# One kernel, one change: the once normalised rows are made from x by columns in later steps instead of in the first stage

## Chip, cores, metric

One Trainium2 chip, all 8 cores. Each core computes half the positions (1024 of 2048) of one of the four batch elements. The metric is the device time of the slowest core, in microseconds (us). The median before is 2211.39 us (3 runs, 2209.4 to 2213.63). "DVE" is the vector engine, "ACT" the scalar engine, "POOL" GpSimd, "PE" the matrix engine, "SP" the engine that only starts DMAs here.

## What is computed

A transformer block whose attention and feed-forward run side by side on the same normalised input:

```python
x = L0_attn_X                        # (4, 2048, 2048) float32
xn = _layernorm(x, axis=-1)          # normalised once
# attention: normalises xn once more, QKV, rope on half of each head, softmax, W_out
Xn = (xn - mu) * rsqrt(var + 1e-5) * ln_w + ln_b
qkv = einsum('bsd,df->bsf', Xn, W_in)
out = einsum('bsd,df->bsf', ctx, W_out) + xn
# feed-forward: 8-bit weights, scale per row
g = einsum('bsh,ih->bsi', xn, Wg);  u = einsum('bsh,ih->bsi', xn, Wu)
ffn = einsum('bsi,hi->bsh', silu(g) * u, Wd)
return x + (out) + ffn
```

So three things are made from x: the twice normalised rows `Xn` (projections), the once normalised rows `xn` (feed-forward), and the sum x + xn, which is added at the end (residual).

## The kernel before

Every large product is done with seven block products instead of eight (Strassen-Winograd form), so each operand exists as seven tiles, the given quarters and sums of them, numbered 1, 2, 6, 5, 7, 3, 4 in the order of use (`ORDER`). A *step* `s` of the projection stage is one block of output columns; it is 14 *slots* `x`, one matmul unit (8 matmuls of 128x512) each: products 1, 2, 6, 5, 7, 3, 4 for g = 0 and g = 1. A unit's number is u = 14s + x. Steps 0 to 3 make Q, 4 and 5 V, 6 to 9 K, 10 and 11 V, 12 and 13 K, 14 and 15 V, 16 and 17 K, 18 and 19 V. After that come the gate/up stage with attention beside it (448 units), the output projection and the down projection.

Nothing is scheduled at run time. Every engine walks the same list of slots and does at each one what a table or a condition on (s, x) says, in that order, so an instruction that waits holds up all that stands behind it on its engine.

**First stage.** SP starts the loads of row tiles `xt` 0 to 7 (1 MB each), the constants, and the rope tables `cos`, `sin` (1 MB each). DVE takes the statistics of a row tile (`stats_vector`, L1060, four BATCH_NORM_STATS and one aggregate), ACT makes scale and bias (`scale_scalar`), and ACT (`row_scalar`, tiles 0, 2, 4, 6) or POOL (`row_pool`, L1773, tiles 1, 3, 5, 7) normalises the row in place. PE transposes it in "chunks": `chunk_tensor` (L740), 4 transposes of 128x128 to one bank; chunks 0 to 15 cover row tiles 0 to 3, chunks 16 to 31 tiles 4 to 7. ACT evicts each chunk to the operand tile `X` with ln_w and ln_b (`chunk_scalar`, L1569). Then DVE reads the same bank again and multiplies it by `ri` (`rows_vector`, L1073): that takes the second normalisation off and leaves the once normalised rows in `xnst`. Three banks take turns, and a bank is free when both have read it. SP stores `xnst` to `xns` in DRAM (`spill_x`, L415, five stores, 4 MB). `ri` is made by ACT (`back_scalar`: Exp, L1556) and transposed by PE (`half_tensor`, L719).

PE does chunks 0 to 15, then units 0 to 3 of step 0, then `half_tensor(1)` and chunks 16 to 31, then the rest of step 0. `X` tiles of the products 5, 6, 7, 4 are made by DVE in `sum_rows`; in the first stage it waits for `xnst` stores too, since `xnst` 0 and 1 lie where those tiles go. The weights of parts 0 and 1 are loaded by POOL (`load_w`, L1787, 4 loads a part, float32 in DRAM, float16 in SBUF) between its row tiles; POOL and DVE make their sums (`sum_pool`, L1798, L1802; `sum_weights`, L1106, L1112). In `proj_pool` the load of part 2 waits for the stores of `xnst` 2 and 3, which lie in its buffer. `PREP` names the parts that POOL loads at slot 0 of a step: one part in steps 0 to 4, 6, 7, 8, 10, 12, 14, 16, two in steps 9, 13, 17.

Row tiles 8 to 15 are loaded later, get their statistics at `STATS_AT` in steps 0 to 3 and are transposed beside the units of steps 2 to 4 (`LATE_T`).

**Residual.** In steps 5 to 19, every 6 units (`XR`), DVE takes a tile of x by columns (128x512, loaded by SP from `xtp` to one of four buffers `xs`, 12 units ahead, `XLOAD`), multiplies it by the row 1 + rstd and adds the row -mean*rstd (`rest_vector`, L1169, L1171; both rows stand in banks 6 and 7, `wide_scalar`, `wide_tensor`), and SP stores it to `xres` three units later (`XSTORE`). 32 tiles. In step 18 `load_rows` loads `xns` for the gate stage.

Around it, in a step with rope (Q and K), each half of a result goes DVE `final_vector` (L1188), PE `turn_tensor` (L840), DVE `turn_vector` (L1205, L1209) with POOL's `turn_pool` (L1853) beside it, then ACT squares (L1641, L1642), POOL `square_pool` (L1858), PE `norm_tensor` (L847), DVE `norm_vector` (L1216); `norm_tensor` i of step s - 1 waits until DVE has read the one before it. SP stores each result (`store_o`, L513).

## Time and profile before

| | |
|---|---|
| median of 3 runs | 2211.39 us |
| profiled execution, span of the slowest core | 2226.3 us |
| spans of the 8 cores | 2197.9 to 2226.3 us |
| PE busy | 2100.7 us, 94% |
| DVE busy | 1713.9 us, 77% |
| ACT busy | 1029.7 us, 46% |
| POOL busy | 1115.4 us, 50% |
| chain that ended last | PE 75%, DVE 11%, issue 7%, DMA 4% |

The profile is one execution; its span is the time from the first to the last instruction of the slowest core (core 0). In lists of instructions in order of time, the columns are start and duration (of the whole group, where several are merged), engine, line, operation, output<-input, shape and count, and in brackets how long the engine had idled before it and what released it. A line with SPq or POOL and DMA_DIRECT2D is the issue of a DMA, not its transfer.

### The profile page before, as it was taken

What the parts mean: (1) busy time and instruction counts of PE and PEld (TensorE: products, weight loads), DVE (VectorE), ACT (ScalarE), POOL (GpSimd) and SP (SyncE); (2) the same over time, 40 slices, a digit from 0 to 9 for tenths busy, and PEclk for the clock granted to TensorE, in tenths of its full rate; (3) what the DMA queues carried; (4) which work ended last, traced back from release to release, by engine and by line L of the source; (5) the groups of instructions that cost most, each with busy time, mean ns of one, the idle gap of its engine ahead of it and who ended that gap; (6) DMA issues with size and microseconds to landing.
All of it is one profiled execution on the core that took longest, in us unless ns stands there. A gap on an engine that the chain in (4) does not pass through costs nothing.

```text
span 2226.3 us, 37551 instructions; the slowest of 8 cores (2197.9 to 2226.3 us)
## 1 busy us (share of the span) xinstructions
PE 2100.7 (94%) x10280; PEld 1047.9 (47%) x10426; DVE 1713.9 (77%) x1992; ACT 1029.7 (46%) x1553; POOL 1115.4 (50%) x658
## 2 busy tenths in 40 slices
PE   3589999999999999999999999999999999999998
PEld 2334754666574444444444444444444444444443
DVE  5575536536547799988978999888888659999996
ACT  6245513222224555555555555555552026566663
POOL 2265326535323555555555555545553416666665
PEclk8797889999999999999999999999999999999999
DMA  9655245546684465663334333423227843545454
GB/s 267 185 105 112 70 97 126 131 96 150 115 225 145 110 170 138 156 146 108 110 125 139 119 111 122 135 91 128 98 95 221 258 140 115 161 142 173 161 179 189
DMA packets 135463, 315.13 MB, mean 142 GB/s; under 512 B 12768, under 2 KB 78432, under 8 KB 123488
## 3 DMA queue, kind: packets, MB, share of 16 engines
q1 hardware_dynamic: 121056, 279.15, 38.7%
q0 software_dynamic: 14208, 33.56, 10.8%
q8 instruction: 96, 1.57, 0.3%
q14 instruction: 103, 0.84, 0.1%
HBM read 270.72 MB, written 83.89 MB: 159 GB/s over the span
## 4 chain that ended last, share of the span: by engine, by line
PE 75%; DVE 11%; issue 7%; DMA 4%; ACT 1%; DVEq 0%; SPq 0%; POOL 0%; ACTq 0%; POOLq 0%
PE bank L889 27%; PE bank L1007 15%; PE bank L793 12%; PE bank L787 8%; PE bank L959 4%; PE bank L907 4%; PE bank L928 3%; DMA xns<-xnst 1%; PE bank L740 1%; DMA dw<-dwq 1%; DVE bank L1315 1%; DVE hop L1362 1%; DVE wsum L1342 1%; PE bank L915 1%; DVE wsum L1334 1%
## 5 line engine op out<-in xcount | busy, mean ns | idle before, releaser
L889 PE MATMUL bank<-X,wsum 128*128 128x512 f16 x2048 | 495.7, 379 | 9.3 <-ACT cb L1693 6.7
L1677 ACT ACTIVATE ebig<-bank,biasc 128x512 bf16<-128x512 f32 x512 | 336.9, 686 | 335.8 <-PE bank L907 333.5
L1007 PE MATMUL bank<-hb,dw 128*128 128x512 bf16 x1756 | 386.0, 379 | 6.5 <-DVE out_acc L1487 2.9
L889 PE MATMUL bank<-X,raw 128*128 128x512 f16 x1536 | 373.9, 379 | 9.3 <-DVE cb L1353 3.5
L793 PE MATMUL bank<-X,ws 128*128 128x512 f16 x1344 | 325.9, 399 | 17.4 <-DVE ws L1112 12.0
L889 PEld LDWEIGHTS bank<-X,wsum 128*128 128x128 f16 x2048 | 199.9, 98 | 257.0 <-issue 22.2
L1898 POOL TENSOR_TENSOR tsum<-tsum,ebig 128x2048 f32<-128x2048 f32 x64 | 269.7, 4214 | 82.0 <-ACT ebig L1677 82.0
L1007 PEld LDWEIGHTS bank<-hb,dw 128*128 128x128 f16 x1792 | 174.7, 98 | 217.8 <-issue 9.0
L889 PEld LDWEIGHTS bank<-X,raw 128*128 128x128 f16 x1536 | 149.5, 98 | 195.8 <-issue 20.8
L793 PEld LDWEIGHTS bank<-X,ws 128*128 128x128 f16 x1344 | 135.5, 102 | 187.8 <-issue 69.6
L787 PE MATMUL bank<-ws,X 128*128 128x256 f16 x1792 | 213.7, 284 | 4.4 <-DVE ot L1188 4.1
L1487 DVE SCALAR_TENSOR_TENSOR out_acc<-bank,dsc_sb,out_acc 128x512 f32<-128x512 f32 x256 | 177.3, 744 | 31.4 <-PE bank L1007 27.2
L787 PEld LDWEIGHTS bank<-ws,X 128*128 128x128 f16 x1792 | 181.6, 102 | 33.9 <-issue 6.3
L907 PE MATMUL bank<-q,k 128*128 128x512 f16 x512 | 194.0, 379 | 0.0
L1731 ACT ACTIVATE dw<-dw,n_c 128x2048 f16<-128x2048 f16 x64 | 125.1, 1992 | 91.9 <-DMA dw<-dwq 91.9
L1893 POOL TENSOR_TENSOR tsum<-ebig 128x2048 f32<-128x2048 bf16 x32 | 132.4, 4136 | 66.0 <-ACT ebig L1677 43.4
L928 PE MATMUL bank<-ebig,v 128*128 128x512 bf16 x426 | 161.5, 379 | 0.0
L1937 POOL TENSOR_TENSOR out_acc<-out_acc,da 128x512 f32<-128x512 f32 x64 | 80.2, 1274 | 160.7 <-DVE out_acc L1487 147.7
L1334 DVE TENSOR_TENSOR wsum<-raw 128x1024 f16<-128x1024 f16 x64 | 93.0, 1453 | 81.6 <-PE bank L889 81.6
L1188 DVE TENSOR_TENSOR ot<-bank,pa 128x512 f16<-128x512 f32 x56 | 38.5, 690 | 118.0 <-PE bank L787 61.1
L1903 POOL TENSOR_TENSOR ca<-ca,ca 128x512 f32<-128x512 f32 x32 | 48.4, 1513 | 159.5 <-DVE ca L1351 140.5
L1342 DVE TENSOR_TENSOR wsum<-raw,wsum 128x1024 f16<-128x1024 f16 x64 | 117.9, 1843 | 1.0 <-PE bank L889 1.0
(138 smaller groups left out, 2999.9 us busy)
## 6 DMA issues: line engine op xcount, KB each, us to landing
raw<-guq SPq DMA_DIRECT2D x64, 1024.0 KB, 6.7
dw<-dwq SPq DMA_DIRECT2D x64, 512.0 KB, 5.0
hops<-hop SPq DMA_DIRECT2D x32, 896.0 KB, 3.5
hb<-hops SPq DMA_DIRECT2D x56, 512.0 KB, 7.8
ws<-wip POOLq DMA_DIRECT2D x96, 256.0 KB, 7.3
xt<-xb SPq DMA_DIRECT2D x16, 1024.0 KB, 10.2
vd<-ot SPq DMA_DIRECT2D x64, 128.0 KB, 2.6
xs<-xtp SPq DMA_DIRECT2D x32, 256.0 KB, 4.3
```

The source lines that it names most:

```text
L787: m = e.matmul(bank[:, 256 * i:256 * i + 256], x[:, o:o + 128], self.wpos(parts_of(s, g)[c // 4], k)[:, c % 4 * 256:c % 4 * 256 + 256], st ...
L793: m = e.matmul(bank[:, :], w[:, c * 128:c * 128 + 128], x[:, c * 512:c * 512 + 512], start=(starts and c == 0), stop=(c == 7), skip_group_ ...
L889: mm = e.matmul((two if k in (2, 7, 4) else one)[:, :], src[:, o + c * 128:o + c * 128 + 128], self.xop[XOP[k]][:, c * 512:c * 512 + 512], ...
L907: e.matmul(self.psc[n % 2][:, :], self.k[h % 2][:, kb * 128:(kb + 1) * 128], self.q[h % 2][:, u % 2 * 512:u % 2 * 512 + 512], start=True, ...
L928: e.matmul(self.pcx[u % 2][:, :], self.v[p % 2][:, kb * 256 + hh * 128:kb * 256 + (hh + 1) * 128], self.ebig[:, kb * 512:kb * 512 + 512], ...
L1007: mm = e.matmul((two if k in (2, 7, 4) else one)[:, :], self.dw[m % 8][:, o + c * 128:o + c * 128 + 128], self.hb[r % 2][k][:, c * 512:c * ...
L1342: e.tensor_sub(s[:, 3072:4096], w[:, 1024:2048], s[:, 1024:2048]).then_inc(self.s_ws, 1)
L1487: e.scalar_tensor_tensor(a, src[:, :], self.dsc[:, cb:cb + 1], a, ALU.mult, ALU.add).then_inc(done, 1)
L1677: e.activation(self.ebig[:, kb * 512:kb * 512 + 512], self.psc[n % 2][:, :], AF.Exp, bias=self.biasc[:, c:c + 1], scale=SCALE).then_inc(se ...
L1731: e.activation(w, w, AF.Identity, bias=self.n128[:, :]).then_inc(self.s_dc, 1)
L1893: e.tensor_add(t[:, :], eb[:, 0:2048], eb[:, 2048:4096]).then_inc(self.s_sm, 1)
L1898: e.tensor_add(t[:, :], t[:, :], eb[:, o:o + 2048]).then_inc(self.s_sm, 1)
```

## The change

The first stage no longer makes the once normalised rows: `rows_vector`, `half_tensor`, `ri`, `xnst` and `spill_x` are gone. Chunks 0 to 31 go to four banks in turn; ACT evicts the even ones and DVE the odd ones (`chunk_vector`), and PE does all 32 before step 0. POOL normalises tiles 1, 3, 4, 5, 6 and half of 7, ACT tiles 0, 2 and the other half of 7. POOL issues its first weights only when row tile 6 has landed; SP loads the rope tables in halves, the first once part 0 of the weights has landed and the second in step 1, and row tiles 8 to 13 later than before. In steps 5 to 16, `rest_vector` makes xn = x * rstd - mean*rstd in one buffer `xn`; one unit later ACT casts it to float16 (`take_scalar`, to `xnb`), and POOL adds it to x (`rest_pool`, in `xs`). SP stores `xnb` to `xns` and `xs` to `xres`, three units after `rest_vector`. `xs` has two buffers, the load is issued four units ahead, and the tiles follow one another every 5 units. The diff, cut to what is spoken of (the rest are buffers, semaphores and counts that follow):

```diff
-XR = [14 * 5 + 1 + 6 * i for i in range(16)] + [14 * 12 + 5 + 6 * i for i in range(16)]
-XLOAD = {u - 12: i for i, u in enumerate(XR)}
+XR = [14 * 5 + 1 + 5 * i for i in range(16)] + [14 * 11 + 4 + 5 * i for i in range(16)]
+XLOAD = {u - 4: i for i, u in enumerate(XR)}
+XTAKE = {u + 1: i for i, u in enumerate(XR)}
 XSTORE = {u + 3: i for i, u in enumerate(XR)}
 XMAKE = {u: i for i, u in enumerate(XR)}
 
-WIDE = {14 * 4 + 8: 0, 14 * 11 + 11: 1}
-XSN = [8] * 4
+WIDE = {14 * 4 + 8: 0, 14 * 10 + 10: 1}
+XSN = [16, 16, 0, 0]
...
-        self.xs = [at(f"xs{i}", [128, 512], F32, o) for i, o in enumerate((194304, 196352, 198400, 200448))]
+        self.xs = [at(f"xs{i}", [128, 512], F32, 194304 + 2048 * i) for i in range(2)]
+        self.xn = at("xn", [128, 512], F32, 198400)
+        self.xnb = [at(f"xnb{i}", [128, 512], F16, 200448 + 1024 * i) for i in range(2)]
...
+    def load_turn(self, e, b):
+
+        o = 1024 * b
+        for name, dst in (("cosp", self.cos), ("sinp", self.sin)):
+            e.dma_start(out=dst[:, o:o + 1024], in_=self.d[name][:, o:o + 1024]).then_inc(self.s_const[1 + 2 * b], 16)
...
     def first_sync(self, e):
         for t in range(4):
             self.load_x(e, t)
         self.load_c(e, 0, "idf", self.idf)
-        self.load_c(e, 1, "lnwc", self.lnw)
-        self.load_c(e, 2, "lnbc", self.lnb)
+        self.load_c(e, 0, "lnwc", self.lnw)
+        self.load_c(e, 0, "lnbc", self.lnb)
         for t in range(4, 8):
             self.load_x(e, t)
-        self.load_c(e, 3, "pmat", self.pm)
-        self.load_c(e, 4, "cosp", self.cos)
-        self.load_c(e, 5, "sinp", self.sin)
-        self.load_c(e, 6, "gscp", self.gsc)
-        self.load_c(e, 7, "uscp", self.usc)
-        self.load_c(e, 8, "dscp", self.dsc)
+        self.load_c(e, 1, "pmat", self.pm)
+        self.weights_landed(e, 0)
+        self.load_turn(e, 0)
+        self.weights_landed(e, 1)
         e.wait_ge(self.s_tr, 16)
-        for t in (8, 9, 10, 11):
-            self.load_x(e, t)
-        self.spill_x(e, 0, 8, 0, 0, 8)
-        self.spill_x(e, 1, 16, 0, 8, 16)
-        e.wait_ge(self.s_tr, 32)
-        for t in (12, 13):
-            self.load_x(e, t)
-        self.spill_x(e, 3, 28, 1, 8, 14)
-        self.spill_x(e, 2, 31, 1, 0, 8)
-        self.spill_x(e, 4, 32, 1, 14, 16)
-
-    def spill_x(self, e, i, n, q, lo, hi):
-
-        e.wait_ge(self.s_tn, n)
-        e.dma_start(out=self.d["xns"][:, lo:hi, q * 512:(q + 1) * 512],
-                    in_=self.xnst[i][:, :].rearrange("p (c t) -> p c t", t=512)).then_inc(self.s_xd[i], 16)
+        self.load_x(e, 8)
+        self.weights_landed(e, 2)
+        self.load_x(e, 9)
+        self.load_x(e, 10)
+        self.load_c(e, 2, "gscp", self.gsc)
+        self.load_c(e, 2, "uscp", self.usc)
+        self.load_c(e, 2, "dscp", self.dsc)
+
+    def weights_landed(self, e, p):
+        for b in range(4):
+            e.wait_ge(*self.loaded(p, b))
...
+                if (s, x) == (1, 1):
+                    e.wait_ge(self.s_tr, 32)
+                    self.load_x(e, 11)
+                    self.load_x(e, 12)
+                if (s, x) == (1, 9):
+                    self.load_x(e, 13)
+                    self.load_turn(e, 1)
...
-            e.wait_ge(self.s_xm, i + 1)
-            e.dma_start(out=self.d["xres"][i % 16, :, i // 16 * 512:i // 16 * 512 + 512], in_=self.xs[i % 4][:, :]
-                        ).then_inc(self.s_xo[i % 4], 16)
+            c, o = i % 16, i // 16 * 512
+            e.wait_ge(self.s_xb, i + 1)
+            e.dma_start(out=self.d["xns"][:, c, o:o + 512], in_=self.xnb[i % 2][:, :]).then_inc(self.s_xd[i % 2], 16)
+            e.wait_ge(self.s_xa, i + 1)
+            e.dma_start(out=self.d["xres"][c, :, o:o + 512], in_=self.xs[i % 2][:, :]).then_inc(self.s_xo[i % 2], 16)
         if u in XLOAD:
             i = XLOAD[u]
-            if i >= 4:
-                e.wait_ge(self.s_xo[i % 4], 16 * (i // 4))
-            if i == 0:
-                self.rows_stored(e)
-            if i in (2, 18):
-
-                e.wait_ge(self.s_bT, 4 if i == 2 else 6)
-            e.dma_start(out=self.xs[i % 4][:, :], in_=self.d["xtp"][i % 16, :, i // 16 * 512:i // 16 * 512 + 512]
-                        ).then_inc(self.s_xl[i % 4], 16)
-
-    def rows_stored(self, e):
-        for i in range(5):
-            e.wait_ge(self.s_xd[i], 16)
+            if i >= 2:
+                e.wait_ge(self.s_xo[i % 2], 16 * (i // 2))
+            e.dma_start(out=self.xs[i % 2][:, :], in_=self.d["xtp"][i % 16, :, i // 16 * 512:i // 16 * 512 + 512]
+                        ).then_inc(self.s_xl[i % 2], 16)
...
+        for q in range(2):
+            e.wait_ge(self.s_xra, 2 + q)
+            e.wait_ge(self.s_xrp, (2, 6)[q])
+            for n in range(16 * q, 16 * q + 16):
+                self.chunk_tensor(e, n)
 
     def pst(self, n):
-        return self.bank[(6, 7, 4)[n % 3]] if n < 32 else self.bank[6 + n % 2]
+        return self.bank[4 + n % 4] if n < 32 else self.bank[6 + n % 2]
...
+    def evicted(self, e, n):
+
+        if n < 32:
+            e.wait_ge(self.s_te, (n + 2) // 2)
+            e.wait_ge(self.s_td, (n + 1) // 2)
+        else:
+            e.wait_ge(self.s_te, n - 15)
 
     def chunk_tensor(self, e, n):
         q, c = n // 16, chunk_of(n)
-        if 3 <= n < 32:
-            e.wait_ge(self.s_te, n - 2)
-            e.wait_ge(self.s_tn, n - 2)
+        if 4 <= n < 32:
+            e.wait_ge(self.s_td if n % 2 else self.s_te, (n - 4) // 2 + 1)
         elif 32 <= n < 34:
-            e.wait_ge(self.s_te, 32)
-            e.wait_ge(self.s_tn, 32)
+            self.evicted(e, 31)
         elif n >= 34:
-            e.wait_ge(self.s_te, n - 1)
+            self.evicted(e, n - 2)
...
-        self.stats_vector(e, 4)
-        self.rows_vector(e, 0, 4)
-        self.stats_vector(e, 5)
-        self.rows_vector(e, 4, 8)
-        self.stats_vector(e, 6)
-        self.rows_vector(e, 8, 12)
-        self.stats_vector(e, 7)
-        self.rows_vector(e, 12, 16)
+        for t in range(4, 8):
+            self.stats_vector(e, t)
+            for n in (4 * t - 15, 4 * t - 13):
+                self.chunk_vector(e, n)
+        for p in range(4):
+            self.chunk_vector(e, 17 + 4 * p)
+            self.chunk_vector(e, 19 + 4 * p)
+            self.sum_rows(e, 0, 5, p)
+            self.sum_rows(e, 0, 6, p)
         for p in range(2):
             self.sum_weights(e, p, 6)
-        for p in range(4):
-            self.rows_vector(e, 16 + 4 * p, 20 + 4 * p)
-            self.sum_rows(e, 0, 5, p)
-            self.sum_rows(e, 0, 6, p)
+
+    def chunk_vector(self, e, n):
+
+        q, c = n // 16, chunk_of(n)
+        k, o = ((1, 2), (4, 3))[q][c // 8], c % 8 * 512
+        e.wait_ge(self.s_tr, n + 1)
+        if n == 1:
+            e.wait_ge(self.s_const[0], 48)
+        e.tensor_scalar(self.X[0][XOP[k]][:, o:o + 512], self.pst(n)[:, :], self.lnw[:, c:c + 1], self.lnb[:, c:c + 1],
+                        ALU.mult, ALU.add).then_inc(self.s_td, 1)
...
-        t = self.xs[i % 4]
-        e.wait_ge(self.s_xl[i % 4], 16 * (i // 4 + 1))
-        e.wait_ge(self.s_bT, 2 + 2 * (i // 16) + 2)
-        e.tensor_mul(t[:, :], t[:, :], self.prow[0][:, :]).then_inc(self.s_xr, 1)
+        e.wait_ge(self.s_xl[i % 2], 16 * (i // 2 + 1))
+        e.wait_ge(self.s_bT, 2 * (i // 16) + 2)
+        if i:
+            e.wait_ge(self.s_xb, i)
+            e.wait_ge(self.s_xa, i)
+        e.tensor_mul(self.xn[:, :], self.xs[i % 2][:, :], self.prow[0][:, :]).then_inc(self.s_xr, 1)
         e.wait_ge(self.s_xr, i + 1)
-        e.tensor_add(t[:, :], t[:, :], self.prow[1][:, :]).then_inc(self.s_xm, 1)
+        e.tensor_add(self.xn[:, :], self.xn[:, :], self.prow[1][:, :]).then_inc(self.s_xm, 1)
...
-                self.row_scalar(e, t)
-        self.back_scalar(e, 0)
+                self.row_scalar(e, t, D)
         e.wait_ge(self.s_const[0], 48)
-        e.wait_ge(self.s_const[0], 48)
-        for q in range(4):
-            for n in range(4 * q, 4 * q + 4):
-                self.chunk_scalar(e, n)
-            self.scale_scalar(e, 4 + q)
-            if q % 2 == 0:
-                self.row_scalar(e, 4 + q)
-        self.back_scalar(e, 1)
+        for t in range(4, 8):
+            self.chunk_scalar(e, 4 * t - 16)
+            self.chunk_scalar(e, 4 * t - 14)
+            self.scale_scalar(e, t)
+        self.row_scalar(e, 7, D // 2)
+        for n in range(16, 32, 2):
+            self.chunk_scalar(e, n)
         for g in range(2):
             self.keep_scalar(e, 0, "a", g)
-        for n in range(16, 32):
-            self.chunk_scalar(e, n)
+        for q in range(2):
+            self.back_scalar(e, q)
...
+    def take_scalar(self, e, i):
+
+        e.wait_ge(self.s_xm, i + 1)
+        if i in (0, 16):
+            e.wait_ge(self.s_bT, 2 * (i // 16) + 2)
+        if i >= 2:
+            e.wait_ge(self.s_xd[i % 2], 16 * (i // 2))
+        e.activation(self.xnb[i % 2][:, :], self.xn[:, :], AF.Copy).then_inc(self.s_xb, 1)
...
-        self.row_pool(e, 1)
+        self.row_pool(e, 1, 0)
+        self.row_pool(e, 3, 0)
+        self.row_pool(e, 4, 0)
+        e.wait_ge(self.s_in[6], 16)
         for b in range(2):
             for p in range(2):
                 self.load_w(e, p, b)
-        self.row_pool(e, 3)
-        self.row_pool(e, 5)
+        self.row_pool(e, 5, 0)
+        self.row_pool(e, 6, 0)
+        self.row_pool(e, 7, D // 2)
         for p in range(2):
             self.load_w(e, p, 2)
             self.load_w(e, p, 3)
-        self.row_pool(e, 7)
         for p in range(2):
             self.sum_pool(e, p, 7)
             self.sum_pool(e, p, 5)
 
-    def row_pool(self, e, t):
+    def row_pool(self, e, t, lo):
         e.wait_ge(self.s_sc, t + 1)
-        e.tensor_scalar(self.xt[t][:, :], self.xt[t][:, :], self.sc[:, t:t + 1], self.nm[:, t:t + 1],
+        e.tensor_scalar(self.xt[t][:, lo:D], self.xt[t][:, lo:D], self.sc[:, t:t + 1], self.nm[:, t:t + 1],
                         ALU.mult, ALU.add).then_inc(self.s_xrp, 1)
+
+    def rest_pool(self, e, i):
+
+        t = self.xs[i % 2]
+        e.wait_ge(self.s_xm, i + 1)
+        e.wait_ge(self.s_xl[i % 2], 16 * (i // 2 + 1))
+        e.tensor_add(t[:, :], t[:, :], self.xn[:, :]).then_inc(self.s_xa, 1)
...
-                if p == 2:
-
-                    e.wait_ge(self.s_xd[2], 16)
-                    e.wait_ge(self.s_xd[3], 16)
```

## Rows read from the trace of the kernel before

**Rows 1.** Spans and mean granted clock: the profiled core and the other die.
```profile
core 0: 2226.3 us, clock 0.970
...
die 1 (median of its cores): 2202.2 us, clock 0.986
```
**Rows 2.** Waits of PE, 0 to 130 us: us in total, times, longest.
```profile
PE bank L719 <- ACT bt L1556: 24.5, 1, 24.5
PE bank L740 <- DVE xnst L1073: 20.0, 9, 5.4
PE bank L793 <- DVE ws L1112: 12.0, 2, 7.3
```
**Rows 3.** Timeline, 22 to 59 us: first transposes and first four units.
```profile
22.25 2.04 POOL L1773 TENSOR_SCALAR xt<-xt,sc,nm 128x2048 f32<-128x2048 f32 x1 [2.13 <-ACT nm L1536]
...
30.35 0.69 DVE L1073 TENSOR_TENSOR xnst<-bank,ri 128x512 f16<-128x512 f32 x1 [0.35 <-ACT X L1569]
...
43.61 2.46 DVE L1060 BATCH_NORM_STATS2 bst<-xt 128x6 f32<-128x512 f32 x4
...
44.15 2.10 ACT L1540 ACTIVATE xt<-xt,nm,sc 128x2048 f32<-128x2048 f32 x1
...
47.85 1.08 PE L740 MATMUL bank<-idf_sb,xt 128*128 128x128 f32 x4 [2.92 <-DVE xnst L1073]
...
50.06 8.78 PE L793 MATMUL bank<-X,ws 128*128 128x512 f16 x32 [1.12 <-ACT X L1569]
```
**Rows 4.** Timeline, 82 to 132 us: rest of step 0, start of step 1.
```profile
82.85 0.63 PE L740 MATMUL bank<-idf_sb,xt 128*128 128x128 f32 x4 [1.40 <-DVE xnst L1073]
...
86.97 3.57 PE L793 MATMUL bank<-X,ws 128*128 128x512 f16 x8 [3.49 <-DVE X L1090]
...
99.25 2.74 POOL L1787 DMA_DIRECT2D ws<-wip  x5 [37.11 <-DMA xns<-xnst]
...
103.35 1.49 DVE L1209 TENSOR_TENSOR ot<-ra,rs 128x512 f16<-128x512 f16 x1 [11.13 <-POOL ra L1853]
...
107.29 3.57 PE L793 MATMUL bank<-X,ws 128*128 128x512 f16 x8 [7.33 <-DVE ws L1112]
...
115.48 5.05 PE L793 MATMUL bank<-X,ws 128*128 128x512 f16 x16 [4.62 <-DVE ws L1112]
...
122.53 9.01 PE L793 MATMUL bank<-X,ws 128*128 128x512 f16 x40
```
**Rows 5.** Stretches: busy us of PE, PEld, DVE, ACT, POOL, then granted clock, DMA share, GB/s.
```profile
40.00:44.00 4.00, 2.96 (x13) 2.62 (x14) 2.98 (x6) 1.60 (x5) 2.21 (x5) 0.50 1.01 223
...
92.00:96.00 4.00, 4.00 (x20) 1.82 (x19) 0.21 (x1) 1.19 (x2) 0.00 (x0) 1.00 1.08 383
```
**Rows 6.** Loads and stores of `xs` issued at 361 to 362 and at 388 to 389 us: landing.
```profile
DMA to landing us min/median/max: 8.2/8.5/8.9
DMA to landing us min/median/max: 13.1/13.3/13.6
```
**Rows 7.** Timeline, 383 to 396 us: the start of step 9.
```profile
383.54 3.20 POOL L1787 DMA_DIRECT2D ws<-wip  x6
...
385.72 9.01 PE L793 MATMUL bank<-X,ws 128*128 128x512 f16 x40
...
388.52 0.66 SPq L490 DMA_DIRECT2D xs<-xtp  x1
...
394.31 0.68 DVE L1169 TENSOR_TENSOR xs<-xs,bank 128x512 f32<-128x512 f32 x1
```
**Rows 8.** The page's groups of POOL and DVE; busy, mean ns; idle, releaser.
```profile
L1937 POOL TENSOR_TENSOR out_acc<-out_acc,da 128x512 f32<-128x512 f32 x64 | 80.2, 1274 | 160.7 <-DVE out_acc L1487 147.7
...
L1188 DVE TENSOR_TENSOR ot<-bank,pa 128x512 f16<-128x512 f32 x56 | 38.5, 690 | 118.0 <-PE bank L787 61.1
```
**Rows 9.** DVE's groups by shape, 290 to 690 us.
```profile
L1209 DVE TENSOR_TENSOR ot<-ra,rs 128x512 f16<-128x512 f16 x32 | 37.9, 1184 | 3.3
```
**Rows 10.** Waits of PE, 420 to 560 us.
```profile
PE bank L847 <- DVE mx L1216: 5.0, 3, 3.6
```

More of the change, by code:

```diff
@@ L261, in __init__ @@
         sem = lambda name: st.enter_context(nc.semaphore(name))
-        self.s_const = [sem(f"s_const{i}") for i in range(3)]
+        self.s_const = [sem(f"s_const{i}") for i in range(4)]
         self.s_vconst = sem("s_vconst")
@@ L277, in __init__ @@
         self.s_bT = sem("s_bT")
-        self.s_ri = sem("s_ri")
         self.s_tr = sem("s_tr")
         self.s_te = sem("s_te")
-        self.s_tn = sem("s_tn")
-        self.s_xd = [sem(f"s_xd{i}") for i in range(5)]
+        self.s_td = sem("s_td")
+        self.s_xb = sem("s_xb")
+        self.s_xa = sem("s_xa")
+        self.s_xd = [sem(f"s_xd{i}") for i in range(2)]
         self.s_t = {k: sem(f"s_t{k}") for k in (5, 6, 7, 4)}
@@ L515, in load_rows @@
     def load_rows(self, e, i, k, half, th):
+        if i == 0:
+            for z in range(2):
+                e.wait_ge(self.s_xd[z], 16 * 16)
         e.wait_ge(self.s_p[k], 2 * 18 + 2)
@@ L595, in load_xt @@
         if i == 0:
-            for z in range(4):
+            for z in range(2):
                 e.wait_ge(self.s_xo[z], 16 * XSN[z])
@@ L1306, in fold_vector @@
         else:
-            for z in (2, 3):
-                e.wait_ge(self.s_xo[z], 128)
+            e.wait_ge(self.s_xb, 32)
+            e.wait_ge(self.s_xa, 32)
+            for z in range(2):
+                e.wait_ge(self.s_xd[z], 16 * 16)
         e.tensor_add(self.es[u % 2][:, :], t[:, 0:512], t[:, 512:1024]).then_inc(self.s_es, 1)
@@ L1617, in keep_scalar @@
             e.wait_ge(read, by)
-        if s == 0 and what == "b" and g:
-            e.wait_ge(self.s_tn, 32)
         e.activation(dst[g][:, :], self.pab[g][0][:, :], AF.Copy).then_inc(done, 1)
```

101 lines of the change are left out of this document (32 added, 69 removed).

## The prediction

> **What bounds the kernel now.** I read the spans and clocks of the cores first, then PE's waits by stretch, then the timeline of the first 135 us, and last the stretch from 290 to 690 us with SP's DMAs. PE is busy 94% of the span, and the chain that ended last is 75% PE. So time is only to be had where PE idles, and nearly all of that is in the first 130 us: 24.5 us before the first transpose, 20.0 us in nine waits of the transposes for DVE's product L1073, 12.0 us in two waits for DVE's weight sums [rows 2]. From step 1 on, PE idles for a few us per 130 us (the largest, 3.6 us, on the reading of a bank by DVE) [rows 10]. Hence a us saved before step 1 is a us of the end, and a us of new wait in steps 5 to 16 is a us lost.
>
> **The sum's base.** The profiled core's span is 2226.3 us at a mean granted clock of 0.970; the other die took 2202.2 at 0.986 [rows 1]. The page lists no time beside the span, so the sum is made against 2226.3, and the difference is laid on the median of the three runs, 2211.4, which is 0.7% below it.
>
> **First stage, up to step 1.** Before, PE's first transposes wait for POOL's row 3, which ends at 22.25 + 2.04 = 24.3 [rows 3]. That stays: row tiles 0 to 3 are handled as before, and PE saves only its four transposes for `ri`, about 1 us. Then one chunk costs PE 1.08 us at half clock [rows 3] and 0.63 at full [rows 4]; the clock is at its lower level, 0.50, in 40 to 44 us, after PE had stood still between chunks, and at 1.00 in 92 to 96, where it is busy without a gap [rows 5].
>
> Chunks 0 to 15: now DVE evicts only every second one, and a bank is read by one engine instead of ACT and then DVE. For four chunks DVE needs one tile's statistics (2.46) and two evictions (priced like L1073, 0.69 each) [rows 3], 3.8 us; PE needs 4 x 1.08 = 4.3 at half clock. PE is the longer. So 16 x 1.08 = 17.3 us, ending at 41.6, instead of 48.9 (47.85 + 1.08). Bounds: 15.2 (DVE's 4 x 3.8) to the 23.5 of today.
>
> Between: tile 7's statistics are behind DVE's evictions, then its scale on ACT, then half a row on each of two engines, 2.10 / 2 = 1.05 us [rows 3]. I take 2.5 us in all, to 44.1 (bounds 1 to 5).
>
> Chunks 16 to 31: per four chunks DVE does two evictions and two sums of X, about 4 x 0.69 = 2.8 us, more when POOL's sums run beside them; PE 2.5 to 4.3. I take 14.5 us for the 16, to 58.6 (bounds 16 x 0.63 = 10.1 and 16 x 1.08 = 17.3). Weights are no cause of delay here: the second half of them is issued after row 7, at about 44, and I estimate the last POOL sum at 62, before unit 5 needs it.
>
> Units 0 to 3 of step 0 follow at once, 8.78 us [rows 3], to 67.4. Today unit 4 starts at 86.97 [rows 4]: 19.6 us earlier.
>
> The rest of step 0: today PE then waits 7.33 us for the sum of weights, since DVE waited for POOL's `ra` (11.13 us), and POOL stood 37.11 us in the load of part 2, on the stores of `xnst` [rows 4]. These stores are gone, so that chain goes. What is late next is the second wait, 4.62 us at 115.48: DVE makes four sums of X and two of weights in a row with POOL beside it. That order isn't touched, and I keep it. So step 1 begins at 122.53 - 19.6 - 7.3 = 95.6: **26.9 us earlier** (bounds 15 and 35: today's 23.5 us for chunks 0 to 15 with the longest of the other terms, and all at their least).
>
> Steps 1 to 4: tiles 8 to 13 are loaded later, but SP issues tile 8 after the weights of part 1 (about 55) and needs it at slot 10 of step 0 (about 85); tiles 11 and 12 are issued at slot 1 of step 1 and needed nine slots, some 18 us, later. With the cover of a 10 us landing (page, `xt`), nothing; without it a few us. I take 0, bounds 0 to 5.
>
> **Steps 5 to 16: work.** DVE does the same two operations per tile. ACT gets 32 casts, priced like its evictions, 0.60 us, 19 us in all, on an engine 46% busy over the span. POOL gets 32 adds of 128x512 float32, 1.27 us by the nearest row [rows 8], 41 us. SP gets 32 more issues of 0.4 us. All this lies beside PE: 0. If the POOL add isn't covered it costs what the port rival below gives.
>
> **Steps 5 to 16: the load of x.** Here is a new wait. `xs` was loaded 12 units ahead, now 4 units, and a unit is 9.01 / 5 = 1.8 us [rows 7]: 7.2 us. Loads of x that follow a step's weight loads take longer. Issued at 361 and 362, after one part's four loads, load and store of `xs` took 8.2 and 8.9; issued at 388 and 389, after two parts, 13.1 and 13.6 [rows 6]. SP is also late there: its slot 13 waits for the last rope result, so in step 9 the issue is at 388.52, 2.8 us after the step's PE began (385.72), and DVE's work on `xs` in slot 5 is at 394.31, that is 8.6 us into the step [rows 7]. DVE waits in order, and behind `rest_vector` stand the reading of the norm bank (needed by PE in slot 4) and the rope product (needed in slot 5). The new tables put these loads at a step's start:
>
> - tile 6 (used slot 3 of step 7) and tile 9 (slot 4 of step 8): issued at +2.8, landed at +2.8 + 8.2 = +11.0, wanted at about +8.0. DVE is 3 us late, PE too: 3 + 3.
> - tile 12 (slot 5 of step 9, two parts): +2.8 + 13.1 = 15.9 against 8.6, and PE waits in the same slot: 7.3.
> - tile 22 (slot 6 of step 13, two parts): its load must also wait for the store of tile 20, 13.6 late. DVE is 8 us late, but PE wants its result only in slots 10 to 12: 2.
> - tiles 24 and 30 come just after a step's loads: 1 each, less than their 3 us of lateness.
>
> That is 17 us; since a PE that waits gives SP and the DMAs time for the next, I take **15 us lost** (bounds 3 and 50: only tile 12 half hit, or all eleven loads that fall in the first six slots of a step with weights hit at 3 to 13 us).
>
> **The sum.** -26.9 + 15 = -12. 2226.3 becomes 2214, and on the median 2211.4 becomes **2199.5 us** (0.995).
>
> **A rule against the change.** L1209, two SBUF inputs, takes 1.18 us where L1188 with a bank as input takes 0.69, beside the same POOL [rows 8, 9]. The Trainium skill, "SBUF — State Buffer", section "SBUF: two separate sides", says that a DVE operation with two SBUF inputs and a POOL operation that reads SBUF lock each other out for a whole instruction. By that rule, which the trace bears out here, each of the 32 adds can hold DVE; by it the 15 us lost would be about 39, as the third rival reckons.
>
> **Rivals.**
>
> 1. *The landing of x is hidden.* For it: tiles loaded in the middle of a step land in little time (page, median 4.3 us), and part 2's loads could be issued while POOL waits ahead of PE. Against: the rows at 361 and 388. Then only 3 us is lost: 2211.4 - 26.9 + 3 = 2187.5.
> 2. *The two-buffer ring of `xs` is the bound* (slower side). A load waits for the store of two tiles before. In a step with two parts that is 13.6 + 13.1 = 26.7 us from store to landing, against 7 units, 12.6 us: 14 us late, in two steps (9, 13), 28 us, and about 2.5 us in each of seven other loads that fall in a step's first slots, 17 us: 45 us. It decides as soon as the loss is over 26.9. Time: 2211.4 - 26.9 + 45 = 2229.5. Against: in only one of the two steps does PE want the result at once.
> 3. *POOL's adds hold DVE.* 19 of the 32 tiles fall in rope steps, where DVE sits close behind PE; at 1.27 us each, 24 us on top of the forecast: 2223.5. Against: ten of these slots have POOL idle for long stretches, and DVE's operations on banks run at 0.69 beside it.
> 4. *The first stage gives half.* DVE's statistics and the half clock stay as they are, and PE idles through all 32 chunks, since step 0's four units no longer stand between them: chunks 0 to 15 take 20, 16 to 31 take 23, and unit 4 starts at 24.3 + 20 + 2.5 + 23 + 8.8 = 78.6, 8.4 us earlier than today. With the 7.3 that is 15.7 gained and 15 lost: 2210.7.
>
> **Chances and range.** Forecast 0.46, rival 1 0.22, rival 2 0.11, rival 3 0.06, rival 4 0.15. This kernel's measurement tells no change from about 0.2%, 4.4 us: 2207 to 2215.8. The forecast's own spread (2190 to 2210) lies mostly below 2207, 0.40 of its 0.46, the rest is "same"; rival 1 is faster; rivals 2 and 3 slower, 0.17 together, of which 0.02 would still end in "same"; rival 4 is 0.06 faster, 0.08 same, 0.01 slower. Faster 0.68, same 0.16, slower 0.16. The range of 8 in 10 leaves out most of rivals 2 and 3 and the low end of rival 1: 2184 to 2218. The likeliest case alone: 2190 to 2210.
>
> **What would show it.** In the changed profile: first PE transpose at about 24.3; chunk 15 done near 42; unit 0 near 59; no PE wait for DVE's L1073 and no POOL wait for `xns`; step 1 near 96. In steps 7, 8, 9 and 13: DVE idle on DMA `xs` of 3, 3, 7 and 8 us, and PE waits behind it on DVE `mx` or `rs`. The forecast is wrong if step 1 begins later than 108, if DVE never waits for `xs`, or if PE's waits in steps 5 to 16 add up to more than 30 us.

## The result, and the profile after

The changed kernel takes 1.0073 of the time before (95% interval 1.0042 to 1.0103): **slower by 0.7%**, 2227.2 us against 2211.4. (Some executions of either kernel ran with one die at a lower clock; ratios and medians here and below leave them out, and in the profiled execution before it was cores 0 to 3, at 0.970 to 0.972, so cores 4 to 7, at 0.984 to 0.987, are the ones to compare with.) Forecast were 2199.5 and "faster"; range 2184 to 2218. Both terms of the sum had the right sign and the wrong size: the first stage gave 34 us where 27 were forecast, and the late loads of x took back about 40 where 15 were forecast.

The first two answers of the trace: spans and granted clocks (the fastest and the slowest core), and on the slowest the waits of PE in the first 130 us (us in total, times, longest), which answer to [rows 2].

```profile
core 0: 2203.8 us, clock 0.987
...
core 7: 2225.6 us, clock 0.982
```

```profile
PE bank L735 <- POOL xt L1764: 30.4, 2, 25.6
PE bank L735 <- DVE X L1053: 8.2, 4, 3.6
PE bank L841 <- DVE mx L1206: 6.3, 2, 4.2
PE bank L834 <- DVE rs L1195: 2.8, 3, 1.3
PE bank L788 <- DVE ws L1099: 1.1, 1, 1.1
```

PE's 20.0 us of waits for DVE's product are 8.2 us now, and its 12.0 us for sums of weights are 1.1. The timeline of the same core shows the first transposes, chunks 16 to 31, units 0 to 4, and the start of step 1:

```profile
25.63 6.46 PE L735 MATMUL bank<-idf_sb,xt 128*128 128x128 f32 x36 [25.63 <-POOL xt L1764]
...
44.67 6.62 PE L735 MATMUL bank<-idf_sb,xt 128*128 128x128 f32 x36 [4.78 <-POOL xt L1764]
...
59.78 8.93 PE L788 MATMUL bank<-X,ws 128*128 128x512 f16 x40
...
88.97 7.07 PE L788 MATMUL bank<-X,ws 128*128 128x512 f16 x32
```

Step 1 starts at 89 us where it started at 122.5 [rows 4]: 33.5 us earlier. Then the same core's waits from 228 to 650 us, first of the engines, then of SP (in a wait's line stand who waited, for whom, the us in total, how many times, and the longest):

```profile
POOL xs L1772 <- DVE xn L1159: 148.7, 26, 15.7
...
DVE xn L1157 <- DMA xs<-xtp: 61.9, 15, 9.3
...
ACT xnb L1597 <- DVE xn L1159: 35.2, 11, 7.7
...
PE bank L834 <- DVE rs L1195: 18.6, 5, 9.1
PE bank L841 <- DVE mx L1206: 15.4, 10, 4.1
...
PE bank L841 <- POOL sqa L1856: 8.0, 2, 6.4
```

```profile
SPq L490 <- DMA xres<-xs: 62.1, 10, 12.0
```

Before, core 7 showed in the same stretch:

```profile
PE bank L847 <- DVE mx L1216: 7.8, 8, 2.2
PE bank L840 <- DVE rs L1205: 2.6, 3, 1.2
```

There was no wait for `sqa` then, and none of DVE for a load of x or of SP for a store of it. DVE now stands 62 us for tiles of x, and PE's three lines have grown from 10 to 42 us. This table has the starts of steps on the PE, each the median of the cores named, in one profiled execution (us; the last column is the time from the start of step 5 to that of step 18, with the spread over cores):

```
                        step 1   step 5   step 18   steps 5 to 17
before, cores 4 to 7     123.9    262.7    605.0    342 (341 to 346)
before, cores 0 to 3     123.5    273.1    623.0    349 (348 to 353)
after, all cores          89.9    231.7    614.1    384 (379 to 391)
```

Against cores 4 to 7 of before the changed kernel is 34 us ahead at step 1, 31 us ahead at step 5, and 9 us behind at step 18. Steps 5 to 17 hold all 32 tiles of x, and they take about 41 us longer. By step, after minus before: step 7 +7.1, step 8 +3.5, step 9 +10.5, step 12 +7.6, step 13 +10.3, the others together about +3. From step 18 on both kernels do the same work, and the mean core of the timed runs ends 9 us later as well (2204.7 to 2213.9). The slowest core, which is the metric, ends 16 us later: the cores of a timed run before lie about 15 us apart, those after 22 us. Why they spread further isn't shown.

The loss on core 7 has two parts, which the busy time of PE, PEld, DVE, ACT and POOL, the granted clock, the DMA share and the GB/s from step 5 to step 18 show, before and after:

```profile
263.00:604.00 341.00, 331.71 (x2087) 202.70 (x2084) 183.57 (x256) 93.59 (x168) 153.73 (x138) 1.00 0.57 125
```

```profile
232.00:619.00 387.00, 345.26 (x2090) 205.34 (x2087) 189.63 (x260) 110.34 (x200) 195.48 (x170) 0.95 0.53 125
```

PE stands 32 us more, and for the same matmuls it is busy 13.6 us longer, at a mean granted clock of 0.95 instead of 1.00.

Step 9 of the changed kernel, the stretch that answers to [rows 7]: loads of weights, start of the step, SP's store of tile 10 and load of tile 12, DVE's work on tile 12, and PE (the first of the eight loads of weights went out at 346.0 and isn't in the x7); in a second fence the time to landing of that store and of that load.

```profile
346.59 3.72 POOL L1785 DMA_DIRECT2D ws<-wip  x7
...
349.65 7.07 PE L788 MATMUL bank<-X,ws 128*128 128x512 f16 x32
...
349.65 0.46 SPq L486 DMA_DIRECT2D xres<-xs  x1
...
360.14 0.33 SPq L491 DMA_DIRECT2D xs<-xtp  x1
...
367.05 0.69 DVE L1157 TENSOR_TENSOR xn<-xs,bank 128x512 f32<-128x512 f32 x1 [8.73 <-DMA xs<-xtp]
...
369.87 0.58 PE L834 MATMUL bank<-rraw,pm_sb 128*128 128x512 f16 x1 [9.05 <-DVE rs L1195]
...
370.25 3.99 PE L788 MATMUL bank<-X,ws 128*128 128x512 f16 x9
```

```profile
DMA to landing us min/median/max: 10.4/10.4/10.4
...
DMA to landing us min/median/max: 6.6/6.6/6.6
```

Read it downward: the store of the buffer, issued while the weights' loads are under way, takes 10.4 us to land; SP holds the load back for it; the load takes another 6.6; DVE waits 8.7, and with it the rope product that PE wants. PE's next nine matmuls take 3.99 us, where 32 took 7.07 at the step's start.

### The profile page after: what moved, and what is told of

Read it like the earlier page. It is cut to its first block, busy times and chain, and to the rows that moved or that the text cites. A ratio compares the mean times of both kernels' runs of the same rounds, so it can differ in the third digit from the quotient of the medians.

```text
span 2225.6 us, 37884 instructions; the slowest of 8 cores (2203.8 to 2225.6 us)
## 1 busy us (share of the span) xinstructions
PE 2084.7 (94%) x10418; PEld 1034.2 (46%) x10418; DVE 1713.0 (77%) x1975; ACT 1027.4 (46%) x1554; POOL 1165.2 (52%) x692
## 4 chain that ended last, share of the span: by engine, by line
PE 67%; DVE 14%; issue 8%; DMA 7%; ACT 1%; DVEq 1%; SPq 1%; POOL 0%; ACTq 0%; POOLq 0%
PE bank L883 26%; PE bank L1001 15%; PE bank L788 7%; PE bank L782 5%; PE bank L953 4%; PE bank L901 4%; PE bank L922 4%; DMA xs<-xtp 3%; DMA xres<-xs 2%; DVE bank L1307 1%; DMA dw<-dwq 1%; DVE wsum L1334 1%; PE bank L909 1%; DVE bst L1061 1%; PE bank L735 1%
## 5 line engine op out<-in xcount | busy, mean ns | idle before, releaser
L788 PE MATMUL bank<-X,ws 128*128 128x512 f16 x1344 | 316.7, 391 | 1.1 <-DVE ws L1099 1.1
L782 PE MATMUL bank<-ws,X 128*128 128x256 f16 x1792 | 204.7, 276 | 5.7 <-DVE ot L1176 5.5
L922 PE MATMUL bank<-ebig,v 128*128 128x512 bf16 x512 | 194.0, 379 | 0.0
L782 PEld LDWEIGHTS bank<-ws,X 128*128 128x128 f16 x1792 | 176.7, 99 | 31.2 <-issue 8.2
L1608 ACT ACTIVATE pa<-bank 128x512 f32<-128x512 f32 x80 | 47.7, 596 | 159.1 <-PE bank L788 98.4
L1772 POOL TENSOR_TENSOR xs<-xs,xn 128x512 f32<-128x512 f32 x32 | 41.6, 1299 | 148.7 <-DVE xn L1159 148.7
```

Of the source, the lines that this page charges most:

```text
L782: m = e.matmul(bank[:, 256 * i:256 * i + 256], x[:, o:o + 128], self.wpos(parts_of(s, g)[c // 4], k)[:, c % 4 * 256:c % 4 * 256 + 256], st ...
L788: m = e.matmul(bank[:, :], w[:, c * 128:c * 128 + 128], x[:, c * 512:c * 512 + 512], start=(starts and c == 0), stop=(c == 7), skip_group_ ...
L922: e.matmul(self.pcx[u % 2][:, :], self.v[p % 2][:, kb * 256 + hh * 128:kb * 256 + (hh + 1) * 128], self.ebig[:, kb * 512:kb * 512 + 512], ...
```

## The experiments

Each run is timed against the kernel before in the same session. The stretch "steps 5 to 17" is read as above.

**The first stage alone.** The residual of the kernel before, on top of the new first stage.

```diff
-XR = [14 * 5 + 1 + 5 * i for i in range(16)] + [14 * 11 + 4 + 5 * i for i in range(16)]
-XLOAD = {u - 4: i for i, u in enumerate(XR)}
+XR = [14 * 5 + 1 + 6 * i for i in range(16)] + [14 * 12 + 5 + 6 * i for i in range(16)]
+XLOAD = {u - 12: i for i, u in enumerate(XR)}
...
-    def take_scalar(self, e, i):
-    def rest_pool(self, e, i):
```

> The first stage of the changed kernel with the residual of the kernel before (four buffers, loaded 12 units ahead, every 6 units, two DVE operations). Left out: the once normalised rows are not made at all; the gate stage loads four tiles of weights in their place, of the same size, so its numbers are wrong. This prices the first stage by itself. Theories A and B both: step 5 starts about 31 us earlier than before, all of it is kept to the end, 2211 - 31 = 2180 us (2175 to 2187). Theory C, something else gives the gain back after step 1, whatever is done in steps 5 to 16 (tiles 8 to 13 of x loaded later, the second half of the rope tables): 2190 or more.

Measured: 2179.1 us (three runs), 0.9847 (0.9828 to 0.9867). Step 1 at 89.6, steps 5 to 17 in 342 us, as before. The first stage is worth 34 us at the end, and nothing later gives it back.

**No add on POOL.**

```diff
-        if 14 * s + x in XTAKE:
-            self.rest_pool(e, XTAKE[14 * s + x])
...
-            e.wait_ge(self.s_xa, i + 1)
+            e.wait_ge(self.s_xm, i + 1)
             e.dma_start(out=self.d["xres"][c, :, o:o + 512], in_=self.xs[i % 2][:, :])
```

> The changed kernel without the 32 adds of POOL (left out: the once normalised rows are not added to the residual, which is stored as plain x). Loads, stores, casts and two buffers as they are. Theory A (late load of x): 2222 to 2228 us, 0 to 5 us less, since DVE still waits about 60 us for the loads. Theory B (POOL adds hold DVE or come late): 24 to 44 us of the loss go, 2185 to 2203.

Measured: 2217.2 us, 1.0012 (0.9992 to 1.0031), between what the two theories expected; steps 5 to 17 in 370 us. So the 32 adds are worth 13 us of this kernel, but 28 of the 41 lost us stay without them. On core 4 DVE still waits for x:

```profile
DVE xn L1156 <- DMA xs<-xtp: 48.8, 10, 10.0
```

By step, 8 of the 13 us are in step 12, which takes 28 to 34 us on the cores of the changed kernel and 25.0 to 25.1 on every core here. What moved are the weights. On core 7 of the changed kernel, the four loads of step 12's weights, whose step starts at 442.63, in the order of POOL's queue:

```profile
436.66 1.27 POOL L1772 TENSOR_TENSOR xs<-xs,xn 128x512 f32<-128x512 f32 x1 [7.46 <-DVE xn L1159]
437.87 2.17 POOL L1785 DMA_DIRECT2D ws<-wip  x4
```

and on core 7 without the adds, where step 12 starts at 439.31:

```profile
419.18 0.58 POOL L1783 DMA_DIRECT2D ws<-wip  x1 [11.34 <-PE bank L782]
422.62 0.53 POOL L1783 DMA_DIRECT2D ws<-wip  x1 [2.86 <-PE bank L782]
429.60 1.08 POOL L1783 DMA_DIRECT2D ws<-wip  x2 [6.45 <-PE bank L782]
```

On all eight cores the loads are issued 20 to 9 us ahead of step 12 without the adds and 4.8 to 3.2 us ahead with them, since an add that waits for DVE's `xn` stands before them on POOL. They then meet the store of tile 17 at the step's start: it lands in 9.5 us with the adds (issued at 443.03) and in 2.4 without (issued at 439.69). The same shift, from some 20 us ahead to 3, is in step 6.

**Three buffers, x eight units ahead.** `rs`, a scratch of DVE, takes the place of `xn`, DVE writes the float16 rows itself, and the freed 2 KB per partition are a third buffer.

```diff
-XLOAD = {u - 4: i for i, u in enumerate(XR)}
-XSTORE = {u + 3: i for i, u in enumerate(XR)}
+XLOAD = {u - 8: i for i, u in enumerate(XR)}
+XROWS = {u + 1: i for i, u in enumerate(XR)}
+XSTORE = {u + 2: i for i, u in enumerate(XR)}
...
-        e.tensor_mul(self.xn[:, :], self.xs[i % 2][:, :], self.prow[0][:, :]).then_inc(self.s_xr, 1)
+        e.tensor_mul(self.rs[:, :], self.xs[i % 3][:, :], self.prow[0][:, :]).then_inc(self.s_xr, 1)
...
-        e.tensor_add(self.xn[:, :], self.xn[:, :], self.prow[1][:, :]).then_inc(self.s_xm, 1)
+        e.tensor_add(self.xnb[i % 2][:, :], self.rs[:, :], self.prow[1][:, :]).then_inc(self.s_xm, 1)
```

> The changed kernel, complete, with three buffers for x and the load 8 units ahead instead of two and 4. The room comes from DVE writing the once normalised rows in float16 at once (its first operation writes the scratch tile of the rope product, the second the float16 tile), which also takes the 32 casts from ACT and lets the store of x wait only for POOL, two units after. Theory A: 8 units are 14.5 us, more than the 13.6 us landing seen after two parts of weights, so DVE waits for x less than 10 us in all and the time is 2190 us (2183 to 2200). Theory B: 2212 or more, as the adds stay and one of their inputs is only narrower.

Measured: 2188.6 us, 0.9892 (0.985 to 0.9933), steps 5 to 17 in 346 us. DVE's wait on the worst core is

```profile
DVE rs L1165 <- DMA xs<-xtp: 7.3, 3, 4.1
```

This version does the whole computation and beats both kernels.

**x not loaded.** Everything as changed, but only tiles 0 and 1 come from DRAM, POOL subtracts where it added, and the wait for the store moves from SP to POOL (shown is the part on the loads).

```diff
-            if i >= 2:
-                e.wait_ge(self.s_xo[i % 2], 16 * (i // 2))
-            e.dma_start(out=self.xs[i % 2][:, :], in_=self.d["xtp"][...]).then_inc(self.s_xl[i % 2], 16)
+            if i < 2:
+                e.dma_start(out=self.xs[i % 2][:, :], in_=self.d["xtp"][...]).then_inc(self.s_xl[i % 2], 16)
```

> The changed kernel with the tile of x loaded only for the first two of the 32 tiles (left out: 30 loads; POOL subtracts instead of adds, so that the numbers in the two buffers, used again and again, stay small; all made of them is wrong). POOL's 32 operations, the casts and the 64 stores are kept; the wait for the store moves from SP's load to POOL. Steps 5 to 17 took 349 us before, 383 in the changed kernel, 370 without POOL's adds and 346 with three buffers. Theory A, the late load is the loss: 345 to 352 us here, time 2185 to 2195. Theory B, the adds of POOL cost 13 us by themselves: 358 to 364, time 2200 to 2208.

Measured: 0.9898 (0.985 to 0.9947), 2193.8 to 2195.3 us; steps 5 to 17 in 346 us. With the casts, 32 operations on POOL and the stores in place, the whole loss goes when no tile can be late.

**DVE's cast, but two buffers, four ahead.** What the third buffer and the lead are worth against the cast: the version with three buffers, but with `range(2)`, `i % 2` and `u - 4`.

> Complete kernel: DVE writes the once normalised rows in float16 and the stores go one unit (rows) and two units (residual) after, as in the kernel with three buffers, but with two buffers for x and the load 4 units ahead, as in the changed kernel. It tells what of the 37 us between them is the lead and what the cast. Theory A (lead): steps 5 to 17 stay at 375 to 390 us, time 2220 to 2232. Rival (the cast on ACT, which waits for DVE in order, is a good part): under 365 us, time under 2210.

Measured: 2229.0 us, 1.0057 (1.0023 to 1.0091), steps 5 to 17 in 387 us. The cast on DVE and the store one unit earlier, together, don't shorten it. On core 7, in turn: DVE's and SP's waits; tile 12 in step 9 (start 362.0), its load, DVE and PE; the landing of that load.

```profile
DVE rs L1165 <- DMA xs<-xtp: 49.6, 16, 6.1
...
SPq L495 <- DMA xres<-xs: 2.8, 1, 2.8
```

```profile
366.67 0.38 SPq L498 DMA_DIRECT2D xs<-xtp  x1
...
376.80 0.69 DVE L1165 TENSOR_TENSOR rs<-xs,bank 128x512 f32<-128x512 f32 x1 [6.13 <-DMA xs<-xtp]
...
379.76 0.59 PE L841 MATMUL bank<-rraw,pm_sb 128*128 128x512 f16 x1 [6.58 <-DVE rs L1209]
```

```profile
DMA to landing us min/median/max: 9.8/9.8/9.8
```

SP's wait for the store went from 62 us to 3, and the loss is the same: the load, issued without a wait, now spends the time itself, 9.8 us instead of 6.6. It is issued 4.7 us into the step, not 10.5, and DVE's wait shrinks only from 8.7 to 6.1. The wait of the ring of two buffers is where part of the delay was seen, not its cause.

**Three buffers, five ahead**: `u - 5`.

> The kernel with three buffers for x, the load issued 5 units ahead instead of 8. SP then never waits for the store of three tiles before, but the load has 9 us to land instead of 14.5. Theory A1 (only the time from issue to use matters): DVE waits 25 to 45 us for x, steps 5 to 17 take 360 to 372 us, time 2203 to 2216. Theory A2 (the chain store, then load, in the two-buffer ring is what made it 37 us; a lead of 5 with the buffer free is nearly enough): 347 to 355 us, time 2188 to 2197.

Measured: 2215.8 us, 1.0000 (0.9975 to 1.0026), steps 5 to 17 in 366 us. Against the run before (two buffers, four ahead, 387 us) the third buffer and one unit of lead (1.8 us) halve the loss. What each does alone wasn't run; SP waited only 3 to 7 us for stores in that run, so the third buffer can give little but the unit's lead.

**Three buffers, eight ahead, no add on POOL.**

> The kernel with three buffers and the load 8 units ahead, without POOL's 32 adds (left out: the residual lacks the once normalised rows). With two buffers, leaving the adds out gained about 13 us. Theory A (the adds cost only what they delay in the ring of stores and loads): nothing here, 0 to 3 us, time 2185 to 2190, steps 5 to 17 343 to 347. Theory B (they hold DVE whatever the ring does): again about 10 us or more, time 2180 or less, steps 5 to 17 under 338.

Measured: steps 5 to 17 in 345 us against 346 with the adds; the one timed run that compares took 2194.2 us, too few for a ratio. Where x is early, the 32 adds cost nothing that shows, though the weights of step 12 are again issued only 5 to 3 us ahead with them (20 to 9 without).

**Little traffic of weights.** Order, counts and waits as in the changed kernel, with the loads of parts 11 to 23 cut in width (and the sums of these weights replaced by products and maxima of the same size, which isn't shown).

```diff
+        n = 8 if 11 <= p < 24 else 1024
-        e.dma_start(out=self.wpos(p, (1, 2, 5, 4)[b])[:, :], in_=self.d["wip"][p, :, 1024 * b:1024 * b + 1024]
+        e.dma_start(out=self.wpos(p, (1, 2, 5, 4)[b])[:, 0:n], in_=self.d["wip"][p, :, 1024 * b:1024 * b + n]
```

> The changed kernel with almost no weight traffic in steps 6 to 17: each of the 52 loads of weight parts 11 to 23 brings 8 columns instead of 1024 (left out: the rest of these weights; their sums are replaced by products and maxima of the same size, so that the numbers stay small). The loads of x, the ring of two buffers, the lead of 4 units, POOL's adds and the casts are as in the changed kernel. Theory A, the load of x lands late because it is behind a step's weight loads: DVE waits under 15 us for x between 228 and 650 us, steps 5 to 17 take 345 to 355 us (384 in the changed kernel), time 2187 to 2200. Rival (SP issues the load too late, whatever the DMAs do: its slot 13 waits for the last rope result, and then for the store of two tiles before): DVE still waits 30 us or more, over 365 us, over 2208.

Measured: steps 5 to 17 in 345 us (344 to 348 on the cores); 2192.6 and 2208.3 us in two runs, too few for a ratio. Core 0: DVE's and SP's waits, then the landings of the store at 347.19 and of the load at 350.09 in step 9, the pair that took 10.4 and 6.6 us above.

```profile
DVE xn L1157 <- DMA xs<-xtp: 8.6, 6, 3.1
...
SPq L490 <- DMA xres<-xs: 17.1, 8, 3.8
```

```profile
DMA to landing us min/median/max: 2.8/2.8/2.8
...
DMA to landing us min/median/max: 4.6/4.6/4.6
```

With two buffers, four units of lead, casts and adds all in place, the loss is gone once the weights' bytes are. That names the cause: the transfers of x at a step's start run beside the step's weights, and are slow for it. In the changed kernel the DMA engines are then busy throughout (core 7, 350 to 362 us; one of three stretches, DMA share 1.07 to 1.09):

```profile
354.00:358.00 4.00, 4.00 (x20) 1.83 (x19) 1.66 (x3) 1.57 (x4) 4.00 (x4) 1.00 1.07 210
```

Whether it is these engines that are short or the memory behind them, no run tells apart.

**Three buffers, ten ahead**: `u - 10`.

> Complete kernel with three buffers for x, the load 10 units ahead instead of 8. With leads of 4 (two buffers), 5 and 8 units steps 5 to 17 took 387, 365 and 346 us. Theory A: what is left at 8 units (DVE waits 7 us for x) shrinks to under 4 us, steps 5 to 17 take 343 to 346 us, time 2184 to 2190, the fastest complete kernel. Rival (the store of three tiles before now ends the wait: the load is due 3 units after it, and SP stands longer): no gain or a loss, 346 to 352 us, time 2188 to 2196.

Measured: 2193.3 us, 0.9906 (0.9864 to 0.9948), steps 5 to 17 in 343 to 344 us on all cores. The stretch is as short as expected; the time is no better than with eight ahead (0.9892). DVE never waits for x on any core, while on core 0 SP does for its buffers, and the stretch shows no cost of it:

```profile
SPq L495 <- DMA xres<-xs: 51.8, 11, 7.8
```

**Two buffers, DVE's cast, no add.** Left from the second run: why do the adds cost 13 us if they cost nothing with x early? Either they delay the store, and through the ring the load; or a late DVE makes each add late on POOL, and the work behind it.

> Two buffers, lead 4, float16 rows written by DVE, without POOL's adds (left out: the residual lacks the once normalised rows). In the changed kernel leaving the adds out made steps 5 to 17 13 us shorter (383 to 370), with three buffers nothing (346 to 345). Reading 1 (the adds make the store late, and the load waits for the store): here SP waits only 5 us for stores, so the adds are worth 0 to 4 us: 383 to 388 us, time 2226 to 2232. Reading 2 (a late DVE makes POOL's adds late, and the loads of weights and the rope products behind them on POOL): again 10 to 15 us, 372 to 377 us, time 2214 to 2220.

Measured: 0.997 (0.9937 to 1.0002), 2211.0 us, against 1.0057 with the adds: 0.9% or some 20 us (10 to 30 by the two intervals), in a form where SP hardly waited for a store. Cores 0, 1, 6 and 7 of its profiled execution, whose granted clock was 0.95 to 0.98 in the stretch, took 363 to 373 us for steps 5 to 17, against 383 to 390 with the adds. So the ring isn't the way. On these four cores step 12 takes 25.0 to 25.1 us, where it took 31 to 34 with the adds: once more the weights, issued 20 us ahead of it and not 5.

The adds hold other work too. The changed kernel's step 13 shows it, at tile 22 on ACT, DVE, POOL and PE:

```profile
489.92 0.62 ACT L1630 ACTIVATE sqb<-ot 128x512 bf16<-128x512 f16 x1
...
497.30 0.69 DVE L1157 TENSOR_TENSOR xn<-xs,bank 128x512 f32<-128x512 f32 x1 [9.25 <-DMA xs<-xtp]
...
498.98 1.27 POOL L1772 TENSOR_TENSOR xs<-xs,xn 128x512 f32<-128x512 f32 x1 [8.95 <-DVE xn L1159]
...
500.21 2.71 POOL L1856 TENSOR_TENSOR sqa<-sqa,sqb 128x512 bf16<-128x512 bf16 x2
...
502.06 0.58 PE L841 MATMUL bank<-sqa,eb_sb 128*128 128x512 bf16 x1 [6.39 <-POOL sqa L1856]
```

PE waited for the first of the two sums at 500.21. Its two squares were ready when ACT ended the second at 490.5, and POOL had been idle from 490.0, but at the head of its queue stood the add, which wanted `xn`. Yet this isn't where the 13 us are: without the adds step 13 takes 35.4 to 38.6 us, with them 35.2 to 38.5, as DVE is late there either way.

## Why the prediction was wrong, step by step

- **First stage, -26.9: -33.5 to -34.** First transposes at 25.6 (24.3 forecast). Chunks 0 to 15 took 14.3 us, not 17.3: PE ran at full clock (granted clock 1.00 from 24 to 36 us; 36 transposes in 6.46 us, 0.72 us a chunk), where the sum took the 1.08 of the lower clock. The pause between was 4.8, not 2.5, chunks 16 to 31 took 15.1 (14.5), so unit 0 began at 59.8 (58.6). The 7.33 us wait went, as reckoned. The 4.62 us wait for the weight sums, which the forecast kept because "that order isn't touched", shrank to 1.06: its inputs came earlier too. The run of the first stage alone shows that all of it reaches the end.
- **Steps 1 to 4, 0.** Nearly right: against cores 4 to 7 of before, 34 us ahead at step 1 and 31 at step 5, so 3 us lost, inside the bounds of 0 to 5.
- **Work in steps 5 to 16, 0.** Right with x early: 345 us with no adds, 346 with them. In the changed kernel the adds cost 13. The condition "If the POOL add isn't covered" was asked only of the port between DVE and POOL, not of the weight loads that stand behind the add on POOL and moved from 20 us ahead of step 12 to 5.
- **The rule against the change.** DVE's operation with two inputs in SBUF and a float16 result, in the rope steps from 240 to 650 us (busy us, mean ns), on core 0 of the changed kernel and of the version with three buffers and no adds:

```profile
L1199 DVE TENSOR_TENSOR ot<-ra,rs 128x512 f16<-128x512 f16 x32 | 35.9, 1121 | 3.7 <-DVE rs L1195 0.5
L1212 DVE TENSOR_TENSOR ot<-ra,rs 128x512 f16<-128x512 f16 x32 | 37.9, 1184 | 3.3
```

  It was no slower with 32 adds on POOL (1121 ns) than with none (1184; before 1184 too [rows 9]). The Trainium skill, "SBUF — State Buffer", section "SBUF: two separate sides", has the two engines lock each other out for such pairs, for a whole instruction. The means of that row don't show whether it happens beside POOL's rope products, which are there in every run; the 24 us that the third rival made of it for the adds don't show either: with x early, 346 us against 345.
- **The load of x, +15: about +40.** This is the step that failed, a term of the right kind and the wrong size (41 us between the kernels; 384 against the 344 to 346 of the runs without late tiles). Tile 6 came as told, DVE 3.0 us idle and at work on it 11.1 into the step. Tile 12 had DVE idle for 8.7 (7 forecast), which is in part luck: the load was forecast to go out at +2.8 and take 13.1, and it went out at +10.5, held by the store of tile 10, and took 6.6. But:
  1. *More tiles.* Tile 19, loaded at slot 1 of step 12, stood in no line of the estimate, and its step lost 7.6 us: its load waited for the store of tile 17, which took 9.5 us to land, and DVE idled 6.7. The adds had moved the step's weight loads next to that store; without them it landed in 2.4 us. DVE waits for 14 to 16 tiles on every core, not for six.
  2. *A second order of waiting.* Tile 22 was put at 2 us because "PE wants its result only in slots 10 to 12". PE wanted something else: a sum of squares that stood behind the add on POOL, with its inputs ready. Step 13 lost 10.3, and 9 without the adds, since DVE was late there either way. The prediction asked who stands behind `rest_vector` on DVE, and not who stands behind the two new instructions that wait for it on ACT and POOL. On the core shown they wait 35 and 149 us for `xn`.
  3. *The clock.* After PE's waits of 4.1, 9.1, 6.3 and 6.4 us on this core, in steps 7, 9, 12 and 13, the next matmuls run slowly, eight of them in 3.6 us instead of 1.9 in steps 7 and 13; after one of 2.2 us in step 8 eight take 3.4. The granted clock of that stretch in step 9, with busy us of PE, PEld, DVE, ACT and POOL, DMA share and GB/s:

```profile
368.00:372.00 4.00, 2.13 (x6) 0.84 (x7) 3.69 (x6) 0.00 (x0) 3.27 (x2) 0.50 0.09 33
```

  That is the lower of its two levels, 0.50. [Rows 5] had shown the same in the first stage; the estimate of steps 5 to 16 left it out. PE's busy time on this core, 13.6 us longer from step 5 to step 18, is what it comes to.
  4. *No absorption.* The forecast took 15 of 17 us since a waiting PE "gives SP and the DMAs time". The loss was far above the plain sum of 17, not below it.

  The bounds 3 to 50 of this term held it. The sum of single cases did not come near its upper end because they were priced tile by tile on the queue of DVE alone.
- **The rivals.** The time went to where rival 2 had put it (2229.5, +45 us), but that its number fits is luck. The ring's waits are real (10.4 + 6.6 us at tile 12, 12.4 + 5.5 at tile 22), yet with SP's waits for stores all but gone the loss stayed (387), and with the ring as it is and no weights' bytes it went (345). Rival 1, a hidden landing, is what the kernel does with eight units of lead. Rival 3 saw that the adds could count, 24 us by the port; they count 13, mostly through the weight loads behind them in POOL's queue. Rival 4 is refuted by step 1 at 90.
- **The tests.** Step 1 was not later than 108 and DVE did wait for `xs`; PE's waits from 228 to 650 us add up to 42 us on the three lines above, over the 30 named as refuting, and that sign was the one that spoke.
- **The chances.** Slower got 0.16, though the term's bounds of 3 and 50 stood against a gain of 27: nearly half of that interval ends slower.

Open: where the rest of the adds' 13 to 20 us goes, beside the 8 us of step 12; why the cores lie further apart; and 9 us between the first stage alone (2179.1) and the best complete version (2188.6), of which steps 5 to 17 hold 4.
